# Attention scores in 32-row tiles of TensorE, with their maxima turned on VectorE, in a fused attention and feed-forward block

## The chip, the cores and the metric

The kernel runs on one core of one Trainium2 chip. The metric is the device time of one execution in microseconds, as the median of several.

## What is computed

The input `x` has 16 batch entries of 512 tokens with 128 channels. All is float32.

```python
qkv = layernorm(x) @ qkv_w + qkv_b            # 16 heads of 8 channels
attn = softmax(einsum('bnhd,bmhd->bhnm', q, k) * 8 ** -0.5)
out = einsum('bhnm,bmhd->bnhd', attn, v) @ proj_w + proj_b
x = x + layernorm(out)
h = silu((y @ w1.T) * s1) * ((y @ w2.T) * s2)  # y = layernorm(x); 128 -> 512, ternary weights
h = gelu((h @ h1.T) * sh1)                     # 512 -> 512
h = gelu((h @ h2.T) * sh2)                     # 512 -> 512
x = x + layernorm((h @ w3.T) * s3)             # 512 -> 128
```

## The kernel before

One iteration ("body") is written for batch entry b, and has 64 steps: 16 quarter steps t of four steps i, u = 4t + i. Each of the five engines has its own list, in the same order of bodies and steps, with semaphores between them. In a step TensorE does, in this order:

- **sT** (`transposed_scores`, L479): keys of one 128-token tile against all 512 queries, for one head. Its result goes to one of three PSUM banks, and ScalarE takes the exponential out of it into `probs` (L604).
- **s** (`scores`, L489): queries of one tile against all 512 keys, for one head, six quarter steps ahead of the sT that need it (LEAD). Its only use is the maximum over keys, which VectorE takes (L764). Two PSUM banks.
- **fill** (`fill`): one to three matmuls, or a few transposes, of the rest of the network: the feed-forward layers of the entries b-1, b-2 and b-3 and the projections of b+1 (L381, L397). `FILLS` gives their order and to which of two PSUM banks each goes.

After each quarter step come the **outputs** (`outputs`, L501): probabilities times values (with a column of ones for the sums) for four heads, 16 columns each, at PSUM partitions 0, 32, 64 and 96. Their operands are plain float32; the others are float32r, with each operand split into a high and a low part, so that a product of two takes three terms.

For the scores, `q_rows[:, g]` holds Q's three parts of four heads, 96 rows. `k_rows[:, h]` holds K's for head h in its own 24 of these 96 rows and zeros in the others, so that one product of 96 rows gives one head's scores. Rows 96 to 103 take the negated maxima into the sT product: 8 rows of `q_rows` with the high and low part of each head's maximum per query, and rows of ones in `k_rows` for the head in question. The maxima come as one column per head and query tile; TensorE transposes them (L422, at steps 11, 27, 43 and 59, `MAX_TURNED`) and ScalarE copies them from PSUM to `q_rows` (L524).

All DMAs are issued by SP in one queue, in the order of its `body`: `move_kq` brings a group's Q and K from the split tiles to their rows, `move_o` brings outputs to `o_chan`, and there are the loads of `x_in` and `x_res` and the store of `y_out`. Each waits for its own semaphores, and holds what is behind it.

Of the kernel before, what the change touches and what calls it, by code (L numbers as in the profile page):

```python
# [22 lines left out]
D = C // H  # L23
# [5 lines left out]
QROWS = 3 * 4 * D  # L29
MROWS = 8  # L30
QUARTERS = 4 * G
LEAD = 6
# [7 lines left out]
    [("w3", -3, "act", 1), ("w3T", -3, "dve", 1), ("h2_0", -2, "act", 0), ("xT", 1, "act", 1), ("max1", 0, "act", 1),  # L40
     ("h2_1", -2, "act", 0), ("q", 1, "act", 1), ("proj", -1, "act", 1), ("projT", -1, "dve", 1), ("h2_2", -2, "act", 0),
     ("k", 1, "act", 1), ("max2", 0, "act", 1), ("h2_3", -2, "act", 0), ("x2T", -1, "act", 0), ("v", 1, "dve", 1)]
# [8 lines left out]
MAX_TURNED = {11: 1, 27: 2, 43: 3, 59: 4}  # L51
# [9 lines left out]
def valid(j):  # L61

    return not isinstance(j, int) or 0 <= j < B
# [44 lines left out]
def build(nc, x, qkv_w, qkv_b, proj_w, proj_b, w1_w, w1_s, w2_w, w2_s, h1_w, h1_s, h2_w, h2_s, w3_w, w3_s, out):  # L108
    ctx = ExitStack()
    with ctx:  # L110
# [13 lines left out]
        ones_row = probs[0:1, 0, :, :]  # L124
# [28 lines left out]
        q_split = sb("q_split", [P, 3, N], F32R)  # L153
        k_split = sb("k_split", [P, 3, N], F32R)
        v_tok = sb("v_tok", [P, NT, C])
        maxes = sb("maxes", [P, 2, NT, 4])
        max_split = sb("max_split", [P, 2, NT, MROWS])
# [24 lines left out]
        ones_placed = sem("ones_placed")  # L182
# [22 lines left out]
        max_split_done = sem("max_split_done")  # L205
        o_emptied = sem("o_emptied")
# [47 lines left out]
        def wait_apart(eng, *counts):  # L254
# [9 lines left out]
            eng.wait_ge(consts_pool, 5)  # L264
# [20 lines left out]
        def _(sp):  # L285
# [14 lines left out]
            sp.wait_ge(consts_pool, 5)  # L300
            sp.wait_ge(zeros_dve, 1)
            sp.wait_ge(zeros_pool, 1)
            for i in range(4):
                for row in (QROWS + i, QROWS + 4 + i):
                    sp.dma_start(k_rows[row:row + 1].rearrange("p (g i) n -> p g i n", i=4)[:, :, i, :].bitcast(F32),
                                 ones_row).then_inc(ones_placed, 16)
# [44 lines left out]
        def _(pe):  # L351
            pe.wait_ge(consts_pool, 5)
            pe.wait_ge(w_lo, 1)

            def turn_weights(n, blocks):

                if n == 0:
                    pe.wait_ge(rows_loaded, 16 * 5)
                    for task in ("max3", "k"):
                        wait(pe, emptied["act"], fill_count(0, task, "act"))  # L360
# [544 lines left out]
```

## Time and profile before

| | |
|---|---|
| median of 3 runs | 1626.2 us (1624.8 to 1631.56) |
| span of the profiled execution, first to last instruction | 1621.5 us |
| TensorE matmuls busy | 1471.1 us, 91% |
| VectorE busy | 1212.0 us, 75% |
| ScalarE busy | 1021.5 us, 63% |
| GpSimd busy | 479.0 us, 30% |

The profiled execution has no time of its own beside its span; the median of the runs lies 4.7 us above it. Busy shares are averages over the span. A matmul's record is longer than the time for which it holds the array, since matmuls are pipelined: the distance between two starts tells the latter. PE stands for TensorE's matmuls, PEld for its weight loads, DVE for VectorE, ACT for ScalarE, POOL for GpSimd and SPq for the queue of SP. L479 is line 479 of the kernel.

### The profile page before, as it was taken

What the parts mean: (1) busy time and instruction counts of PE and PEld (TensorE: products, weight loads), DVE (VectorE), ACT (ScalarE), POOL (GpSimd) and SP (SyncE); (2) the same over time, 40 slices, a digit from 0 to 9 for tenths busy, and PEclk for the clock granted to TensorE, in tenths of its full rate; (3) what the DMA queues carried; (4) which work ended last, traced back from release to release, by engine and by line L of the source; (5) the groups of instructions that cost most, each with busy time, mean ns of one, the idle gap of its engine ahead of it and who ended that gap; (6) DMA issues with size and microseconds to landing.
All of it is one profiled execution on the core that took longest, in us unless ns stands there. A gap on an engine that the chain in (4) does not pass through costs nothing. (4 is left out here: it accounts for less than half of the span.)

```text
span 1621.5 us, 24905 instructions
## 1 busy us (share of the span) xinstructions
PE 1471.1 (91%) x7100; PEld 910.5 (56%) x7100; DVE 1212.0 (75%) x2491; ACT 1021.5 (63%) x1642; POOL 479.0 (30%) x618
## 2 busy tenths in 40 slices
PE   3988999999999999999999999999999999998865
PEld 2444655665656566565656655565665656564543
DVE  4888778787878778687877868787787878777332
ACT  0545667676676767666666756667676666767432
POOL 3102223233333323333332323333232333312223
PEclk9999999999999999999999999999999999999977
DMA  5011102111110211111021111102111110100000
GB/s 132 17 37 31 35 20 43 23 40 24 35 29 19 49 23 39 25 38 21 19 49 23 39 23 35 26 19 49 23 39 26 41 25 24 34 15 20 14 1 13
DMA packets 52322, 50.06 MB, mean 31 GB/s; under 512 B 8720, under 2 KB 34704, under 8 KB 52272
## 3 DMA queue, kind: packets, MB, share of 16 engines
q1 hardware_dynamic: 52272, 49.45, 14.1%
q8 instruction: 25, 0.41, 0.1%
q14 instruction: 25, 0.20, 0.0%
HBM read 11.61 MB, written 4.19 MB: 10 GB/s over the span
## 5 line engine op out<-in xcount | busy, mean ns | idle before, releaser
L764 DVE TENSOR_REDUCE maxes<-s_ps 128x1 f32<-128x512 f32 x1024 | 693.4, 683 | 288.8 <-PE s_ps L489 285.1
L604 ACT ACTIVATE probs<-sT_ps 128x512 f32<-128x512 f32 x1024 | 592.7, 599 | 369.6 <-PE sT_ps L479 354.3
L479 PE MATMUL sT_ps<-q_rows,k_rows 104*128 104x512 f32 x1024 | 442.4, 432 | 13.5 <-ACT probs L604 13.5
L489 PE MATMUL s_ps<-k_rows,q_rows 96*128 96x512 f32 x1024 | 423.0, 415 | 21.5 <-DVE maxes L764 15.0
L479 PEld LDWEIGHTS sT_ps<-q_rows,k_rows 104*128 104x128 f32 x1024 | 195.5, 191 | 274.5 <-issue 164.0
L381 PE MATMUL fill_ps<-hid_a,h1T 128*128 128x512 f32 x768 | 240.5, 412 | 44.4 <-DVE hid_a L650 38.3
L501 PE MATMUL o_ps<-probs,v_cols 128*16 128x512 f32 x2048 | 277.1, 614 | 0.3
L381 PE MATMUL fill_ps<-hid_a,h2T 128*128 128x512 f32 x768 | 248.6, 406 | 6.3 <-ACT pre L524 4.7
L489 PEld LDWEIGHTS s_ps<-k_rows,q_rows 96*128 96x128 f32 x1024 | 199.1, 195 | 85.6 <-DVE maxes L764 50.5
L381 PEld LDWEIGHTS fill_ps<-hid_a,h1T 128*128 128x128 f32 x768 | 148.4, 197 | 85.8 <-DVE hid_a L650 44.6
L381 PEld LDWEIGHTS fill_ps<-hid_a,h2T 128*128 128x128 f32 x768 | 141.9, 190 | 39.1 <-ACT pre L524 7.3
L524 ACT ACTIVATE pre<-fill_ps,sh 128x512 f32<-128x512 f32 x128 | 88.0, 687 | 109.0 <-PE fill_ps L381 103.9
L822 POOL TENSOR_TENSOR hid_a<-gated,hid_a 128x512 fp32r<-128x512 f32 x48 | 62.5, 1302 | 184.3 <-DVE hid_a L647 184.3
L822 POOL TENSOR_TENSOR hid_a<-acts,hid_a 128x512 fp32r<-128x512 f32 x32 | 46.6, 1476 | 195.0 <-DVE hid_a L647 195.0
L822 POOL TENSOR_TENSOR hid_b<-acts,hid_b 128x1024 fp32r<-128x1024 f32 x32 | 78.2, 2446 | 86.8 <-ACT hid_b L591 86.8
L813 POOL TENSOR_SCALAR rstd<-mean_var 128x4 f32<-128x4 f32 x64 | 14.5, 227 | 238.7 <-DVE mean_var L628 238.5
L832 POOL TENSOR_TENSOR v_cols<-v_tok,v_bias 128x32 f32<-128x32 f32 x256 | 62.6, 275 | 72.4 <-PE o_ps L501 63.1
L501 PEld LDWEIGHTS o_ps<-probs,v_cols 128*16 128x16 f32 x2048 | 33.5, 94 | 85.1 <-issue 43.1
L381 PE MATMUL fill_ps<-oT,w1T 128*128 128x512 f32 x192 | 58.0, 411 | 16.4 <-POOL oT L819 16.4
L815 POOL TENSOR_TENSOR rstd<-rstd,minus_half 128x4 f32<-128x4 f32 x64 | 67.0, 1046 | 5.3
L529 ACT ACTIVATE acts<-pre 128x1024 f32<-128x1024 f32 x64 | 64.2, 1051 | 0.4
L686 DVE RECIPROCAL o_chan<-o_chan 128x128 f32<-128x128 f32 x64 | 59.8, 939 | 4.1 <-DMA o_chan<-o_group 4.1
(96 smaller groups left out, 1514.2 us busy)
## 6 DMA issues: line engine op xcount, KB each, us to landing
q_rows<-q_split SPq DMA_DIRECT2D x64, 192.0 KB
k_rows<-k_split SPq DMA_DIRECT2D x256, 48.0 KB
o_chan<-o_group SPq DMA_DIRECT2D x256, 32.0 KB
x_in<-in_L_attn_x SPq DMA_DIRECT2D x16, 256.0 KB, 2.7
x_res<-in_L_attn_x SPq DMA_DIRECT2D x16, 256.0 KB, 2.7
out_x<-y_out SPq DMA_DIRECT2D x16, 256.0 KB, 2.7
gated<-in_L_ffn_h_w SPq DMA_DIRECT2D x1, 1024.0 KB, 8.4
acts<-in_L_ffn_h_w SPq DMA_DIRECT2D x1, 1024.0 KB, 10.5
```

What stands on the lines that cost most here:

```text
L381: last = nc.tensor.matmul(bank, w(u), xs(v), start=(a == 0), stop=(a == n - 1))
L479: nc.tensor.matmul(sT_ps[:, sT_bank(u), :], k_rows[0:QROWS + MROWS, h, P * kt:P * kt + P], q_rows[0:QROWS + MROWS, g, :], start=True, stop ...
L489: nc.tensor.matmul(s_ps[:, i % 2, :], q_rows[0:QROWS, g, P * qt:P * qt + P], k_rows[0:QROWS, 4 * g + i, :], start=True, stop=True).then_in ...
L501: last = nc.tensor.matmul(o_ps[32 * i:32 * i + 2 * D, :], v_cols[:, kt, 4 * g + i, :], probs[:, t % 2, i, :], start=(kt == 0), stop=(kt == 3))
L524: nc.scalar.activation(dst, src, ACT.Identity, **kw).then_inc(emptied["act"], 1)
L529: nc.scalar.activation(acts[:, half, :], pre[:, half, :], ACT.Gelu).then_inc(gelu_done, 1)
L604: nc.scalar.activation(probs[:, t % 2, i, :], sT_ps[:, sT_bank(u), :], ACT.Exp, scale=SCALE).then_inc(exp_done, 1)
L686: nc.vector.reciprocal(o_chan[:, 1, part], o_chan[:, 1, part]).then_inc(sums_inverted, 1)
L764: nc.vector.reduce_max(maxes[:, g % 2, qt, i:i + 1], s_ps[:, i % 2, :], AX.X).then_inc(max_done, 1)
L815: pool_ops.tensor_tensor(rstd[ln][:], rstd[ln][:], minus_half[:], ALU.pow).then_inc(rstd_done[ln], 1)
L822: return pool_ops.tensor_tensor(dst[:, 1, part, :], src[:, part, :], dst[:, 0, part, :].bitcast(F32), ALU.subtract)
L832: last = pool_ops.tensor_tensor(v_cols[:, kt, 4 * g:4 * g + 4, 0:2 * D:2], src, bias, ALU.add)
```

## The change

- A head's Q and K rows lie in 32 rows of their own: head i of a group at partitions 32i to 32i+23 of `qk_rows`, its maximum's high and low part at rows 32i+24 and 32i+25. The zeros go. sT is a product of 26 rows, s one of 24, each in one 32-row tile of TensorE. In step i, sT is of head i and s of head i+2 (`SCORED`), so the two lie in different row groups. The step's fill, on all 128 rows, comes behind the two as before.
- The maxima aren't transposed by TensorE any more. VectorE transposes them in 32x32 blocks, SP writes them to HBM (`max_lines`), and two further DMAs bring them to the rows of `qk_rows`. The ScalarE copy goes.
- The scores run eight quarter steps ahead instead of six.
- Q and K are both projected early (steps 12 and 14 instead of 12 and 24), with buffers of their own; K's low part is computed on GpSimd right behind Q's. The order of SP's queue is written anew.
- The initial DMAs of ones go; `qk_rows` is set to ones instead of zeros.

The core of the diff:

```diff
-QROWS = 3 * 4 * D
-MROWS = 8
+HROWS = 32
+QROWS = 3 * D
+MROWS = 2
 QUARTERS = 4 * G
-LEAD = 6
+LEAD = 8
+SCORED = (2, 3, 0, 1)
...
-    + [("max3", 0, "act", 1), ("h1_0", -1, "act", 0), ("h1_1", -1, "act", 0), ("max0", 1, "act", 1),
-       ("h1_2", -1, "act", 0), ("h1_3", -1, "act", 0)]
+    + [("h1_0", -1, "act", 0), ("h1_1", -1, "act", 1), ("h1_2", -1, "act", 0), ("h1_3", -1, "act", 1)]
...
-        k_rows = sb("k_rows", [P, H, N], F32R)
-        q_rows = sb("q_rows", [P, G, N], F32R)
+        qk_rows = sb("qk_rows", [P, G, 2, N], F32R)
...
+        max_turned = sb("max_turned", [P, 2, HROWS])
+        max_lines = nc.dram_tensor("max_lines", (2, 4 * MROWS, N), F32, kind="Internal").ap()
...
-                wait_apart(sp, (k_split_done, j + 1), (sT_done, (j - 1) * 64 + 16 * g + 16))
-                sp.dma_start(q_rows[0:QROWS, g, :].bitcast(F32), q_split[32 * g:32 * g + 32].bitcast(F32)).then_inc(kq_moved[g], 16)
+                wait_apart(sp, (q_split_done, j + 1), (k_split_done, j + 1), (sT_done, (j - 1) * 64 + 16 * g + 16))
                 for i in range(4):
                     h = 4 * g + i
-                    sp.dma_start(k_rows[24 * i:24 * i + 24, h, :].bitcast(F32), k_split[D * h:D * h + D].bitcast(F32)).then_inc(kq_moved[g], 16)
+                    sp.dma_start(qk_rows[HROWS * i:HROWS * i + QROWS, g, :, :].bitcast(F32),
+                                 qk_split[D * h:D * h + D].bitcast(F32)).then_inc(kq_moved[g], 16)
+
+            def write_max(j, g):
+                if not valid(j):
+                    return
+
+                older = (g + 2) % G
+                wait_apart(sp, (max_turned_done, 4 * j + g + 1), (max_moved[older], 32 * (j + g // 2)))
+                sp.dma_start(max_lines[g % 2].rearrange("h (k c n) -> c (h k) n", k=NT, n=HROWS), max_turned[:, g % 2, :]).then_inc(max_written, 16)
+
+            def move_max(j, g):
+                if not valid(j):
+                    return
+
+                wait_apart(sp, (max_written, 16 * (4 * j + g + 1)))
+                lines = max_lines[g % 2].rearrange("(i m) n -> i m n", m=MROWS)
+                for m in range(MROWS):
+                    sp.dma_start(qk_rows[QROWS + m::HROWS, g, 0, :].bitcast(F32), lines[:, m, :]).then_inc(max_moved[g], 16)
...
                 move_kq(b, 3)
+                write_max(b, 1)
                 move_o(b - 1, 3)
+                move_max(b, 1)
                 if valid(b + 2) and (not isinstance(b, int) or b + 2 >= 1):
                     wait_apart(sp, (emptied["act"], fill_count(b, "xT", "act")))
                     sp.dma_start(x_in[:], xr[b + 2]).then_inc(x_in_loaded, 16)
+                write_max(b, 2)
+                if valid(b - 3):
+                    wait_apart(sp, (out_added, b - 2))
+                    sp.dma_start(outr[b - 3], y_out[:]).then_inc(out_stored, 16)
+                move_max(b, 2)
+                move_kq(b + 1, 0)
                 if valid(b):
                     wait_apart(sp, (x_mid_done, b))
                     sp.dma_start(x_res[:], xr[b]).then_inc(x_res_loaded, 16)
-                if valid(b - 3):
-                    wait_apart(sp, (out_added, b - 2))
-                    sp.dma_start(outr[b - 3], y_out[:]).then_inc(out_stored, 16)
-                move_kq(b + 1, 0)
+                move_kq(b + 1, 1)
+                write_max(b, 3)
                 move_o(b, 0)
-                for g in (1, 2):
-                    move_kq(b + 1, g)
-                    move_o(b, g)
+                move_max(b, 3)
+                move_o(b, 1)
+                move_kq(b + 1, 2)
+                write_max(b + 1, 0)
+                move_o(b, 2)
+                move_max(b + 1, 0)
...
-                if u in (12, 24) and valid(b + 1):
+                if u in (12, 14) and valid(b + 1):
                     wait(pe, xT_split, b + 2)
-                    a = u // 24
+                    a = u // 14
                     split_product(begin(b, "qk"[a]), [(lambda u: qkvp[:, u, C * a:C * a + C], lambda v: xT[:, v, :])]).then_inc(fill_done, 1)
-                if u in MAX_TURNED:
-                    g = MAX_TURNED[u]
-                    if valid(b + g // 4):
-
-                        wait(pe, max_split_done, 4 * b + g + 1)
-                        bank = begin(b, f"max{g % 4}")
-                        for k in range(NT):
-                            last = nc.tensor.transpose(bank[0:MROWS, P * k:P * k + P], max_split[:, g % 2, k, :], ident[:])
-                        last.then_inc(fill_done, 1)
...
-                    at = (b - 1, "max0") if g == 0 else (b, f"max{g}")
-                    wait(pe, emptied["act"], fill_count(*at, "act"))
+                    wait(pe, max_moved[g], 32 * (b + 1))
 
                 u = 4 * t + i
                 wait(pe, exp_done, n + 1 - {53: 2, 54: 4, 55: 2, 56: 4}.get(u, 3))
-                nc.tensor.matmul(sT_ps[:, sT_bank(u), :], k_rows[0:QROWS + MROWS, h, P * kt:P * kt + P],
-                                 q_rows[0:QROWS + MROWS, g, :], start=True, stop=True).then_inc(sT_done, 1)
-
-            def scores(b, t, i):
+                rows = slice(HROWS * i, HROWS * i + QROWS + MROWS)
+                nc.tensor.matmul(sT_ps[:, sT_bank(u), :], qk_rows[rows, g, 1, P * kt:P * kt + P],
+                                 qk_rows[rows, g, 0, :], start=True, stop=True).then_inc(sT_done, 1)
+
+            def scores(b, t, place):
                 j, g, qt = score_tile(b, t)
                 if not valid(j):
                     return
-                if qt == 0 and i == 0:
-                    wait(pe, kq_moved[g], 80 * (j + 1))
-                wait(pe, max_done, 64 * j + 16 * g + 4 * qt + i - 1)
-                nc.tensor.matmul(s_ps[:, i % 2, :], q_rows[0:QROWS, g, P * qt:P * qt + P],
-                                 k_rows[0:QROWS, 4 * g + i, :], start=True, stop=True).then_inc(s_done, 1)
+                if qt == 0 and place == 0:
+                    wait(pe, kq_moved[g], 64 * (j + 1))
+                wait(pe, max_done, 64 * j + 16 * g + 4 * qt + place - 1)
+                i = SCORED[place]
+                rows = slice(HROWS * i, HROWS * i + QROWS)
+                nc.tensor.matmul(s_ps[:, place % 2, :], qk_rows[rows, g, 0, P * qt:P * qt + P],
+                                 qk_rows[rows, g, 1, :], start=True, stop=True).then_inc(s_done, 1)
...
+            def maximum(b, t, place):
                 j, g, qt = score_tile(b, t)
                 if not valid(j):
                     return
-                n = 64 * j + 16 * g + 4 * qt + i
+                n = 64 * j + 16 * g + 4 * qt + place
+                i = SCORED[place]
                 dve.wait_ge(s_done, n + 1)
-                nc.vector.reduce_max(maxes[:, g % 2, qt, i:i + 1], s_ps[:, i % 2, :], AX.X).then_inc(max_done, 1)
-                if (qt, i) == (3, 3):
-
-
-                    hi = max_split[:, g % 2, :, 0:4].bitcast(F32R)
+                nc.vector.reduce_max(maxes[:, g % 2, i, qt:qt + 1], s_ps[:, place % 2, :], AX.X).then_inc(max_done, 1)
+                if (qt, place) == (3, 3):
+
+
+                    hi = max_split[:, g % 2, :, 0, :].bitcast(F32R)
                     dve.wait_ge(max_done, n + 1)
                     nc.vector.tensor_scalar(hi, maxes[:, g % 2, :, :], -1.0, None, ALU.mult).then_inc(max_hi_done, 1)
                     dve.wait_ge(max_hi_done, 4 * j + g + 1)
-                    nc.vector.scalar_tensor_tensor(out=max_split[:, g % 2, :, 4:8].bitcast(F32R), in0=maxes[:, g % 2, :, :], scalar=-1.0,
-                                                   in1=max_split[:, g % 2, :, 0:4], op0=ALU.mult, op1=ALU.subtract).then_inc(max_split_done, 1)
+                    nc.vector.scalar_tensor_tensor(out=max_split[:, g % 2, :, 1, :].bitcast(F32R), in0=maxes[:, g % 2, :, :], scalar=-1.0,
+                                                   in1=max_split[:, g % 2, :, 0, :], op0=ALU.mult, op1=ALU.subtract).then_inc(max_split_done, 1)
+                    wait_apart(dve, (max_split_done, 4 * j + g + 1), (max_moved[(g + 2) % G], 32 * (j + g // 2)))
+                    nc.vector.transpose(max_turned[:, g % 2, :], max_split[:, g % 2].rearrange("p i m k -> p (i m k)")).then_inc(max_turned_done, 1)
...
+                    pool.wait_ge(k_hi_done, b + 2)
+                    pool_ops.tensor_tensor(qk_split[:, 1, 1, :], k_full[:], qk_split[:, 0, 1, :].bitcast(F32), ALU.subtract).then_inc(k_split_done, 1)
```

## Rows read from the trace of the kernel before

**Rows 1.** The page: the span and the busy time of each engine.

```profile
span 1621.5 us, 24905 instructions
...
PE 1471.1 (91%) x7100; PEld 910.5 (56%) x7100; DVE 1212.0 (75%) x2491; ACT 1021.5 (63%) x1642; POOL 479.0 (30%) x618
```

**Rows 2.** Busy time per stretch: one body and its densest part (us; counts in brackets).

```profile
core 0: us, PE busy (x) PEld busy (x) DVE busy (x) ACT busy (x) POOL busy (x), PEclk, DMA share, GB/s
677.40:771.60 94.20, 89.46 (x445) 56.38 (x441) 74.20 (x154) 64.47 (x103) 29.56 (x38) 0.98 0.14 31
728.00:744.00 16.00, 15.73 (x77) 10.38 (x74) 14.44 (x25) 14.76 (x26) 5.12 (x7) 1.00 0.17 33
```

**Rows 3.** Instruction groups by form over the whole span (busy us, mean ns | idle before, releaser).

```profile
L764 DVE TENSOR_REDUCE maxes<-s_ps 128x1 f32<-128x512 f32 x1024 | 693.4, 683 | 288.8 <-PE s_ps L489 285.1
...
L501 PE MATMUL o_ps<-probs,v_cols 128*16 128x512 f32 x2048 | 277.1, 614 | 0.3
...
L524 ACT ACTIVATE q_rows<-fill_ps 8x512 fp32r<-8x512 f32 x64 | 37.4, 585 | 31.9 <-PE fill_ps L422 28.2
...
L501 PEld LDWEIGHTS o_ps<-probs,v_cols 128*16 128x16 f32 x2048 | 33.5, 94 | 85.1 <-issue 43.1 <-ACT probs L604 34.4 <-DVE o_group L644 6.5
...
L772 DVE SCALAR_TENSOR_TENSOR max_split<-maxes,max_split 128x16 fp32r<-128x16 f32 x64 | 11.2, 175 | 2.2
```

**Rows 4.** TensorE matmuls in order, one step, the outputs, the next pair (start, us).

```profile
705.60 0.40 PE L479 MATMUL sT_ps<-q_rows,k_rows 104*128 104x512 f32 x1
705.84 0.40 PE L489 MATMUL s_ps<-k_rows,q_rows 96*128 96x512 f32 x1
706.07 0.63 PE L381 MATMUL fill_ps<-hid_a,h2T 128*128 128x512 f32 x2
706.63 1.05 PE L501 MATMUL o_ps<-probs,v_cols 128*16 128x512 f32 x8
707.61 0.50 PE L479 MATMUL sT_ps<-q_rows,k_rows 104*128 104x512 f32 x1
707.95 0.40 PE L489 MATMUL s_ps<-k_rows,q_rows 96*128 96x512 f32 x1
```

**Rows 5.** Weight loads of the last part of the same stretch.

```profile
706.63 0.13 PEld L501 LDWEIGHTS o_ps<-probs,v_cols 128*16 128x16 f32 x8 [0.36 <-ACT probs L604]
707.61 0.19 PEld L479 LDWEIGHTS sT_ps<-q_rows,k_rows 104*128 104x128 f32 x1 [0.85 <-issue]
707.72 0.19 PEld L489 LDWEIGHTS s_ps<-k_rows,q_rows 96*128 96x128 f32 x1
```

**Rows 6.** TensorE, a turn of the maxima followed by the outputs.

```profile
1023.64 0.60 PE L422 MATMUL fill_ps<-ident,max_split 128*8 128x128 f32 x4
1024.17 1.05 PE L501 MATMUL o_ps<-probs,v_cols 128*16 128x512 f32 x8
```

**Rows 7.** TensorE at step 47 of the same body.

```profile
747.13 0.96 PE L381 MATMUL fill_ps<-hid_a,h1T 128*128 128x512 f32 x3 [2.63 <-DVE hid_a L650]
748.02 1.75 PE L501 MATMUL o_ps<-probs,v_cols 128*16 128x512 f32 x8
```

**Rows 8.** Who waited for whom in that body (total us, times, longest).

```profile
PE fill_ps L381 <- DVE hid_a L650: 2.6, 1, 2.6
...
PEld s_ps L489 <- DVE maxes L764: 1.0, 2, 0.8
...
PE sT_ps L479 <- ACT probs L604: 0.8, 2, 0.5
```

**Rows 9.** TensorE before the first transposed score.

```profile
30.97 1.22 PE L489 MATMUL s_ps<-k_rows,q_rows 96*128 96x512 f32 x2 [5.00 <-DMA k_rows<-k_split]
32.55 1.40 PE L489 MATMUL s_ps<-k_rows,q_rows 96*128 96x512 f32 x2 [0.36 <-DVE maxes L764]
```

**Rows 10.** GpSimd, the sum that the DMA queue waits for.

```profile
713.99 1.28 POOL L858 TENSOR_TENSOR x_mid<-o_chan,x_res 128x512 f32<-128x512 f32 x1 [2.53 <-DVE o_chan L633]
```

**Rows 11.** DMA issues: from issue to landing.

```profile
x_res<-in_L_attn_x SPq DMA_DIRECT2D x16, 256.0 KB, 2.7
```

More of the change, by code:

```diff
@@ L205, in build @@
         max_split_done = sem("max_split_done")
+        max_turned_done = sem("max_turned_done")
+        max_written = sem("max_written")
+        max_moved = [sem(f"max_moved{g}") for g in range(G)]
         o_emptied = sem("o_emptied")
@@ L298, in _ @@
             sp.dma_start(acts[:], h2_w.rearrange("(o p) i -> p o i", p=P)).then_inc(rows_loaded, 16)
-            sp.wait_ge(consts_pool, 5)
             sp.wait_ge(zeros_dve, 1)
             sp.wait_ge(zeros_pool, 1)
[L303 to L306, printed above, removed]
             def move_kq(j, g):
@@ L358, in turn_weights @@
                     pe.wait_ge(rows_loaded, 16 * 5)
-                    for task in ("max3", "k"):
-                        wait(pe, emptied["act"], fill_count(0, task, "act"))
+                    wait(pe, emptied["act"], fill_count(0, "k", "act"))
+                    wait(pe, emptied["dve"], fill_count(0, "v", "dve"))
                 if n >= 2:
@@ L532, in empty_h2 @@
                 empty(b, f"h2_{o}", pre[:, o, :], scale=sh2[:, o:o + 1])
-            def empty_maxima(b, g):
-                empty(b, f"max{g}", q_rows[QROWS:QROWS + MROWS, g, :], rows=MROWS)
             def other(b, u):
@@ L551, in other @@
                 if u == 12 and valid(b + 1):
-                    wait(act, xT_split, b + 2)
-                    empty(b, "q", turned[:], bias=qk_bias[:, 0:1])
-                if u in MAX_TURNED:
-                    g = MAX_TURNED[u]
-                    if valid(b + g // 4):
-                        empty_maxima(b, g % 4)
+                    wait(act, q_split_done, b + 1)
+                    empty(b, "q", q_full[:], bias=qk_bias[:, 0:1])
+                if u == 14 and valid(b + 1):
+                    wait(act, k_split_done, b + 1)
+                    empty(b, "k", k_full[:], bias=qk_bias[:, 1:2])
                 if u == 16 and valid(b - 1):
@@ L566, in other @@
                     nc.scalar.activation(x_kept[:], x_mid[:], ACT.Identity).then_inc(x_mid_kept, 1)
-                if u == 24 and valid(b + 1):
-                    wait(act, q_split_done, b + 2)
-                    empty(b, "k", turned[:], bias=qk_bias[:, 1:2])
                 if u == 32 and valid(b - 1):
-                    wait(act, k_split_done, min(b + 2, B) if isinstance(b, int) else b + 2)
+                    wait(act, xT_split, min(b + 2, B) if isinstance(b, int) else b + 2)
                     empty(b, "x2T", turned[:])
@@ L691, in other @@
                     nc.vector.tensor_copy(oT[:, 0, :], o_chan[:, 0, :]).then_inc(o_hi_done, 1)
+                if u == 14 and valid(b + 1):
+                    wait_apart(dve, (emptied["act"], fill_count(b, "q", "act")),
+                               *((kq_moved[g], 64 * (b + 1)) for g in range(G)))
+                    nc.vector.tensor_copy(qk_split[:, 0:2, 0, :], twice(q_full)).then_inc(q_hi_done, 1)
                 if u == 15 and valid(b + 1):
-                    wait_apart(dve, (emptied["act"], fill_count(b, "q", "act")),
-                               *((kq_moved[g], 80 * (b + 1)) for g in range(G)))
-                    nc.vector.tensor_copy(q_split[:, 0:2, :], twice(turned)).then_inc(q_hi_done, 1)
+                    wait_apart(dve, (emptied["act"], fill_count(b, "k", "act")))
+                    nc.vector.tensor_copy(qk_split[:, 0:3:2, 1, :], twice(k_full)).then_inc(k_hi_done, 1)
                 if u in (16, 17) and valid(b - 3):
@@ L789, in _ @@
             normalise(LN_IN, 0, x_in, x_in)
-            nc.vector.memset(k_rows[:, 0:H // 2, :].bitcast(F32), 0.0).then_inc(zeros_dve, 1)
+            nc.vector.memset(qk_rows[:, 0:G // 2].bitcast(F32), 1.0).then_inc(zeros_dve, 1)
             nc.vector.memset(o_ps[:], 0.0).then_inc(zeros_dve, 1)
@@ L880, in _ @@
             inverse_deviation(LN_IN, 0)
-            pool_ops.memset(k_rows[:, H // 2:H, :].bitcast(F32), 0.0).then_inc(zeros_pool, 1)
+            pool_ops.memset(qk_rows[:, G // 2:G].bitcast(F32), 1.0).then_inc(zeros_pool, 1)
             pool.wait_ge(small_loaded, 16 * 8)
```

35 lines of the change are left out of this document (12 added, 23 removed).

## Prediction

> **What bounds the kernel now.** I read the busy shares first. TensorE is busy for 91% of the 1621.5 us, VectorE for 75%, ScalarE for 63% [rows 1]. That suggests TensorE, but its ends are modelled, so the second view is one steady body (64 steps, one batch entry), from 677.4 to 771.6: 94.2 us, with VectorE busy for 74.2 and ScalarE for 64.5 [rows 2]. Sixteen such bodies make 1507 of the 1621.5 us. The third view is TensorE's order of starts. A step has one sT, one s and one to three fills, and starts follow each other by 0.23 to 0.24 us (705.60, 705.84, 706.07) [rows 4]: a matmul of 512 columns holds the array for p = 0.235 us, whether it uses 96, 104 or 128 rows. Weight loads are hidden behind the matmul before.
>
> Last come the waits. TensorE stands still in few places of the body: 2.6 us for hid_a's low part (L650) at step 47, 1.0 and 0.8 us for maxima and probabilities [rows 8]; with smaller ones I take some 7 of the 94 us. Step 47 ends the one stretch where TensorE isn't what bounds: from 728 to 744 VectorE is busy for 14.44 and ScalarE for 14.76 of 16 us [rows 2]. So what TensorE gains or loses counts nearly in full outside steps 36 to 47, and hardly inside.
>
> **What a change of tile shape costs.** The outputs (128 rows by 16 columns, in four column tiles) already alternate with full matmuls. Two fills start at 706.07, so the second would release the array at 706.54; the outputs begin at 706.63, d = 0.09 us later. On the way back, the eight outputs run as two rounds of four; the record ends at 707.68, and a single one lasts 0.60 [rows 3], so the second round began at 707.08, 0.45 after the first, and streams until about 707.52. The load of the next sT begins at 707.61, again 0.09 later [rows 4, 5]. Only then is it loaded, in the open: the next load starts at 707.72, l = 0.11 later, and the next matmul 0.34 after sT's instead of 0.235 [rows 4, 5]. So a change of shape costs d = 0.09 to empty the array, and l = 0.11 more when 128 columns of weights must be loaded behind it: 0.20 us.
> The Trainium skill, "TensorEngine Tiling (Array Packing)", Key Properties, says that changing the tiling mode drains TensorE. The trace agrees for column tiles with its 0.09; no row here shows a row tile. By that rule the cost holds for 32-row tiles too, by its absence the sum would be the first rival's.
>
> **TensorE's sum, per body.** The new score matmuls have 26 and 24 rows, in row group i and i+2: the first matmuls of that height, so their price is bounded from both sides. Nothing at all below, as between full matmuls; 0.20 per change above, as at the outputs. I take 0.20, the row nearest in kind.
> - The pair side by side: s starts a few ns behind sT, and 0.235 becomes 0.01: -0.225 in each of 64 steps.
> - 45 steps come behind a full fill and have one behind them: +0.20 to enter, +0.20 to leave, so 0.40 - 0.225 = +0.175 each: +7.9 us.
> - 16 steps come behind outputs, whose change is paid today: +0.20 to leave, -0.225: -0.4 us.
> - Steps 30, 31 and 43 have no fill between them and the next pair or outputs: one entry and one exit for 30 and 31, one entry for 43; 0.60 - 3 x 0.225: -0.1 us.
> - Turning the maxima on TensorE goes: four transposes from 1023.64, and 0.09 before the outputs at 1024.17 are the emptying: 0.44 us [rows 6], four times: -1.8 us.
> TensorE's stream: +5.6 us.
>
> **What the rest takes back.** Of the ordinary steps 8 lie in steps 36 to 47, where VectorE and ScalarE set the pace: 8 x 0.175 = 1.4 is covered; step 43's maxima weren't worth their 0.44 there either. VectorE's two maxima operations (0.175 each [rows 3]) leave this stretch for step 47, as the scores now lead by 8 quarter steps and not 6: -0.35. The waits for maxima and probabilities, 1.8 us [rows 8], arise where TensorE had run ahead: I take 1.2 off. Sum: 5.6 - 1.4 + 0.4 - 0.35 - 1.2 = +3.1. The wait of 2.6 us at step 47 shrinks with it (counted above), and behind it the clock fell: the outputs at 748.02 last 1.75 instead of 1.05 us, as at 1.2 GHz for part of them [rows 7]. A shorter wait may keep 2.4 GHz: 0.7 at most, half of it taken. And emptying an array filled 32 rows deep may take less than one filled 128 deep: a third of 0.09 on 61 exits, 1.8 at most, of which I take 0.8. Together +1.9 per body, x 16 = +31 us.
>
> **The other engines and queues.** VectorE gets four transposes of 128x32 a body, about 0.2 us each by the 0.175 of its neighbour [rows 3]; hidden outside the dense stretch. ScalarE loses four of 0.585 us [rows 3]; it isn't the bound except in that stretch. K's copy, cast and split go from step 24 to 14, with buffers of their own; they are the same instructions, and a group's Q and K now go in four transfers of the same bytes instead of five. On GpSimd K's subtraction (1.28 us, as x_mid's sum of the same size) comes ahead of y_out and x_mid; GpSimd idled 2.53 us before x_mid [rows 10], so both stay in time. The h1 fills alternate between two banks instead of sharing one; TensorE hardly waited for that, and I cost it at nothing.
> The maxima now go by SBUF, HBM, SBUF: one write and two reads in SP's queue. A transfer lands in 2.7 us [rows 11], so the chain takes some 6 us. A group's maxima are ready at step 16g - 17 and wanted at 16g: 17 steps x 94.2/64 = 25 us. What stands ahead of them in SP's queue: for group 3 the load of x_res, which waits for x_mid (714.0, step 26 [rows 10]) while the write is possible only from step 31; for the others an o_group copy at step 4, 37 or 53, with 11 steps or 16 us left. Hidden, with 10 us of cover.
> At the start eight more scores go ahead of the first sT. A pair of them takes 32.55 - 30.97 = 1.58 us [rows 9]: +6.3 us. The eight transfers of ones and half of the zeroing ahead of k_rows go, for which I allow -2. The last body has eight fewer: 8 x 0.235 and part of VectorE's work, -3. Together +1.
>
> **Result.** 1621.5 + 31 + 1 = 1653.5 for the span. The median of the runs, 1626.2, is 4.7 over the profiled span; the same added gives 1658.
>
> **Rivals.**
> 1. *The array isn't emptied for row tiles, or weights are led in regardless: faster.* For it: all these tiles have 128 columns, and only the column tiles of the outputs were seen to cost. Against it: full matmuls have their loads led in behind the one before, and the sT behind the outputs had not, though nothing that the trace names held it ("issue") [rows 5]. If only the load is hidden, a change costs 0.09: 45 x (0.18 - 0.225) + 16 x (0.09 - 0.225) - 0.4 - 1.8 = -6.4 a body, less a fifth for waits: 1540. If nothing is paid, 64 x 0.225 + 1.8 = 16.2 go from TensorE; then VectorE's 74 us bind, and with its present 90% in the dense part (14.44 of 16) a body takes 83: 1626 - 16 x 11 = 1450. It decides once a change costs under 0.12 us (0.24 against 0.225 a step).
> 2. *The two loads of a pair go one after the other.* A 128-column load takes 0.11, so each entry would be 0.11 longer: 61 entries less 11 covered ones, 5.5 a body, +88: 1746. Against it: eight 16-column loads of the outputs take 0.13 together where one takes 0.094 [rows 3, 5]; one after the other at 0.014 each they would reach 0.19.
> 3. *The maxima come late.* If the way through HBM and SP's queue took over 25 us, TensorE would stand at steps 16, 32, 48 and 0; 3 us in each of 64 groups would be +190. Only unexpected queueing speaks for it. Small overruns: 1700.
>
> **Chances.** The forecast 0.55, with 1630 to 1690 as its own range; rival 1 0.28 (half 1540, half 1450); rival 2 0.09; rival 3 0.08. A measurement of this kernel tells about 0.5%, 8 us, from no change. The forecast's case puts 0.03 below and 0.09 within that, 0.43 above. So faster 0.31, same 0.09, slower 0.60. The range leaves out 1450 (0.14) and the far side of rivals 2 and 3 (0.05): 1515 to 1750.
>
> **What would show it.** Right: gaps of 0.3 us between a fill and the next sT's load, and between s and the next fill's load; sT and s starting within 0.02 us; no TensorE wait for the DMA of maxima; a shorter wait at step 47; steps 48 to 63 longer than today. Wrong: the load of a fill beginning during the pair (rival 1), s starting 0.11 behind sT (rival 2), "<-DMA qk_rows" as TensorE's releaser (rival 3), or a granted clock clearly below today's 0.98 in the steady part [rows 2], which would add to any of them.

## The result, and the profile after

The changed kernel takes 1825.9 us (1817.3 to 1843.7, 4 runs) beside 1628.9 us for the kernel before (1624.8 to 1633.8): a ratio of 1.122, 95% interval 1.115 to 1.128. Forecast were 1658 us and 1515 to 1750. The sign was right, the size was not: about 30 us were forecast and 197 came. Where one run of a variant below took over 1.5% longer than the fastest of the same kernel, at a lower clock, the median given is that of the others.

The page of the changed kernel, beside [rows 1]: span, busy times, and the TensorE clock in 40 slices, in tenths.

```profile
span 1828.9 us, 24879 instructions
...
PE 1698.9 (93%) x6844; PEld 737.3 (40%) x6844; DVE 1248.6 (68%) x2555; ACT 999.0 (55%) x1578; POOL 478.4 (26%) x617
...
PEclk9865689989879997977977997896877968998988
```

TensorE is as full as before, and its clock is not: 0.854 on the mean of the span, where the kernel before had 0.976. The digits come and go, so the next view is by bodies. From one first sT to the next, three of the fifteen take 96.6 to 97.0 us, the first 92.2, and the others 99.8 to 112.7. Here are one undisturbed body and one slow one, beside the 94.2 us of [rows 2], then steps 27 to 36 of the same two bodies, and last the two stretches of the slow body in which the clock is low.

```profile
core 0: us, PE busy (x) PEld busy (x) DVE busy (x) ACT busy (x) POOL busy (x), PEclk, DMA share, GB/s
989.70:1086.60 96.90, 92.92 (x431) 40.78 (x427) 76.83 (x159) 62.89 (x99) 29.82 (x38) 0.98 0.15 31
764.40:877.10 112.70, 109.94 (x431) 46.86 (x427) 77.40 (x159) 63.22 (x99) 29.78 (x38) 0.80 0.13 27
1029.00:1046.00 17.00, 15.63 (x75) 6.97 (x76) 11.28 (x30) 12.71 (x19) 3.41 (x7) 0.90 0.25 52
804.00:825.00 21.00, 20.84 (x70) 8.99 (x70) 10.74 (x28) 12.12 (x18) 3.41 (x7) 0.52 0.19 41
804.70:825.10 20.40, 20.24 (x67) 8.70 (x67) 10.04 (x26) 11.78 (x17) 3.41 (x7) 0.50 0.18 41
842.20:866.10 23.90, 23.26 (x63) 8.74 (x63) 8.48 (x15) 6.67 (x11) 3.27 (x6) 0.50 0.11 22
```

The undisturbed body has a clock of 0.98 and is 2.7 us over the old one; the slow one has 0.80 and is 18.5 us over. VectorE's and ScalarE's work is the same in both. In the slow body the low clock covers steps 27 to 36, where it is 0.52, against 0.90 at the same place of the undisturbed one. A second low stretch begins behind the standing at step 47 and lasts until step 56.

**What a change of shape costs.** TensorE's matmuls and weight loads at full clock, beside [rows 4, 5]:

```profile
1017.28 0.50 PE L492 MATMUL sT_ps<-qk_rows 26*128 26x512 f32 x1
1017.29 0.50 PE L504 MATMUL s_ps<-qk_rows 24*128 24x512 f32 x1
1017.71 0.73 PE L405 MATMUL fill_ps<-hid_a,h2T 128*128 128x512 f32 x2
1018.38 0.50 PE L492 MATMUL sT_ps<-qk_rows 26*128 26x512 f32 x1
1018.38 0.50 PE L504 MATMUL s_ps<-qk_rows 24*128 24x512 f32 x1
```

```profile
1017.28 0.18 PEld L492 LDWEIGHTS sT_ps<-qk_rows 26*128 26x128 f32 x1 [0.36 <-ACT probs L612]
1017.28 0.18 PEld L504 LDWEIGHTS s_ps<-qk_rows 24*128 24x128 f32 x1
1017.71 0.30 PEld L405 LDWEIGHTS fill_ps<-hid_a,h2T 128*128 128x128 f32 x2 [0.24 <-issue]
1018.38 0.18 PEld L492 LDWEIGHTS sT_ps<-qk_rows 26*128 26x128 f32 x1 [0.37 <-issue]
```

sT and s start together: 3 or 4 ns apart in over 900 of the trace's 1024 pairs, and so in these rows 0.00 or 0.01. Their loads start together too. The fill's load starts 0.43 behind them: 0.11 for their own loads, 0.235 of streaming and 0.09 to empty the array. Two fills later the next pair begins, 1.10 us after the last. In [rows 4] a step with two fills took 706.54 - 705.60 = 0.94. So the two changes of shape cost 0.39 (two times 0.09 to empty and 0.11 to load), the pair saves 0.235 of streaming, and the step is longer by 0.16; +0.175 was forecast.

**What the low clock costs.** The same kind of step (three 128-column products as its fill), at the low clock, and the place where the clock is high again; then at full clock in another body:

```profile
817.50 0.79 PE L492 MATMUL sT_ps<-qk_rows 26*128 26x512 f32 x1
817.50 0.79 PE L504 MATMUL s_ps<-qk_rows 24*128 24x512 f32 x1
818.22 0.90 PE L405 MATMUL fill_ps<-qkvp,xT 128*128 128x128 f32 x3
819.05 0.79 PE L492 MATMUL sT_ps<-qk_rows 26*128 26x512 f32 x1
...
824.14 1.41 PE L405 MATMUL fill_ps<-oT,w2T 128*128 128x512 f32 x3
825.48 0.49 PE L492 MATMUL sT_ps<-qk_rows 26*128 26x512 f32 x1
825.48 0.50 PE L504 MATMUL s_ps<-qk_rows 24*128 24x512 f32 x1
825.91 0.50 PE L405 MATMUL fill_ps<-oT,w1T 128*128 128x512 f32 x1
```

```profile
1037.33 0.49 PE L492 MATMUL sT_ps<-qk_rows 26*128 26x512 f32 x1
...
1037.75 0.55 PE L405 MATMUL fill_ps<-qkvp,xT 128*128 128x128 f32 x3
1038.23 0.50 PE L492 MATMUL sT_ps<-qk_rows 26*128 26x512 f32 x1
```

A step takes 1.55 instead of 0.90 us. TensorE doesn't stand still meanwhile; it has only the pair, 50 of 128 rows, and a short fill. Ahead of the pair at 825.48, the first with the short records again, lie steps 35 and 36, whose fills are three products of 512 columns on 128 rows each.

The group of VectorE, beside [rows 3]:

```profile
L773 DVE TENSOR_REDUCE maxes<-s_ps 128x1 f32<-128x512 f32 x1024 | 695.9, 685 | 430.0 <-PE s_ps L504 424.7
...
L779 DVE TENSOR_SCALAR max_split<-maxes 128x16 fp32r<-128x16 f32 x64 | 24.6, 384 | 2.2
...
L784 DVE STREAM_TRANSPOSE max_turned<-max_split 128x32 f32<-128x32 f32 x64 | 13.6, 212 | 6.0
...
L781 DVE SCALAR_TENSOR_TENSOR max_split<-maxes,max_split 128x16 fp32r<-128x16 f32 x64 | 11.2, 175 | 2.2
...
L779 DVE TENSOR_SCALAR max_split<-maxes x64: 174/175/1186, 44.3 to 1673.1; 128x16 fp32r<-128x16 f32 x64
```

The last row has the instances of L779 (min/median/max, ns). The mean of 384 is no growth of all of them: 49 still take 175 ns, and twelve, one in most bodies, take 1178 to 1186 (three lie between). Each of the twelve starts 0.12 us behind GpSimd's subtraction for Q's low part and ends 0.03 us behind its end.

No wait of TensorE for the maxima's DMA is in the trace.

### The profile page after: what moved, and what is told of

Same layout as the page of the kernel before. It is cut to its first block, busy times and chain, and to the rows that moved or that the text cites. A ratio compares the mean times of both kernels' runs of the same rounds, so it can differ in the third digit from the quotient of the medians.

```text
span 1828.9 us, 24879 instructions
## 1 busy us (share of the span) xinstructions
PE 1698.9 (93%) x6844; PEld 737.3 (40%) x6844; DVE 1248.6 (68%) x2555; ACT 999.0 (55%) x1578; POOL 478.4 (26%) x617
## 4 chain that ended last, share of the span: by engine, by line
PE 75%; DVE 11%; issue 7%; ACT 4%; POOL 2%; DMA 1%; DVEq 0%; SPq 0%; POOLq 0%; ACTq 0%
PE fill_ps L405 36%; PE sT_ps L492 20%; PE o_ps L516 15%; DVE maxes L773 3%; DVE hid_a L658 2%; PE s_ps L504 2%; PE fill_ps L421 2%; DVE gated L747 2%; ACT acts L544 1%; DVE hid_a L655 1%; ACT L544 1%; ACT probs L612 1%; POOL oT L829 1%; POOL rstd L825 1%; DVE gated L740 0%
## 5 line engine op out<-in xcount | busy, mean ns | idle before, releaser
L504 PE MATMUL s_ps<-qk_rows 24*128 24x512 f32 x1024 | 556.1, 569 | 24.4 <-DVE maxes L773 14.9
L492 PE MATMUL sT_ps<-qk_rows 26*128 26x512 f32 x1024 | 544.1, 559 | 4.1 <-ACT probs L612 3.1
L492 PEld LDWEIGHTS sT_ps<-qk_rows 26*128 26x128 f32 x1024 | 199.2, 205 | 527.3 <-issue 357.0
L516 PE MATMUL o_ps<-probs,v_cols 128*16 128x512 f32 x2048 | 334.8, 732 | 0.0
L405 PE MATMUL fill_ps<-hid_a,h1T 128*128 128x512 f32 x768 | 290.3, 481 | 38.4 <-DVE hid_a L658 35.2
L405 PE MATMUL fill_ps<-hid_a,h2T 128*128 128x512 f32 x768 | 288.8, 459 | 5.4 <-ACT pre L539 4.7
L504 PEld LDWEIGHTS s_ps<-qk_rows 24*128 24x128 f32 x1024 | 204.6, 207 | 57.4 <-DVE maxes L773 46.7
L405 PEld LDWEIGHTS fill_ps<-hid_a,h2T 128*128 128x128 f32 x768 | 133.3, 196 | 95.7 <-issue 75.3
L405 PE MATMUL fill_ps<-oT,w1T 128*128 128x512 f32 x192 | 76.3, 515 | 9.5 <-POOL oT L829 8.1
L740 DVE SCALAR_TENSOR_TENSOR gated<-fill_ps,s_half,pre 128x512 f32<-128x512 f32 x64 | 47.9, 749 | 34.1 <-PE fill_ps L405 32.9
L405 PE MATMUL fill_ps<-oT,w2T 128*128 128x512 f32 x192 | 69.1, 472 | 0.5 <-DVE gated L740 0.5
```

Of the source, the lines that this page charges most:

```text
L405: last = nc.tensor.matmul(bank, w(u), xs(v), start=(a == 0), stop=(a == n - 1))
L492: nc.tensor.matmul(sT_ps[:, sT_bank(u), :], qk_rows[rows, g, 1, P * kt:P * kt + P], qk_rows[rows, g, 0, :], start=True, stop=True).then_in ...
L504: nc.tensor.matmul(s_ps[:, place % 2, :], qk_rows[rows, g, 0, P * qt:P * qt + P], qk_rows[rows, g, 1, :], start=True, stop=True).then_inc( ...
L516: last = nc.tensor.matmul(o_ps[32 * i:32 * i + 2 * D, :], v_cols[:, kt, 4 * g + i, :], probs[:, t % 2, i, :], start=(kt == 0), stop=(kt == 3))
L740: nc.vector.scalar_tensor_tensor(out=gated[:, o, :], in0=fill_ps[:, bank_of(f"up{o}"), :], scalar=s2_half[:, o:o + 1], in1=pre[:, o, :], o ...
```

## Experiments

Two theories on the low clock. Theory 1: the tiles themselves are to blame, through the emptying and loading at each change of shape (1a) or through the few rows in use (1b). Theory 2: the low clock comes from TensorE's waits, above all the long one at step 47, and the tiles only bring it about. The maxima's new way is a third suspect. Before took 1632 to 1634 us beside these runs; each ratio is to it.

**two_steps.** Sketch of the edit:

```diff
-    for i in range(4): transposed_scores(b, t, i); scores(b, t, i); fill(b, 4 * t + i)
+    for first in (0, 2):
+        for i in (first, first + 1): transposed_scores(b, t, i); scores(b, t, i)
+        for i in (first, first + 1): fill(b, 4 * t + i)
```

> The changed kernel with its order on TensorE regrouped: sT and s of two steps (four different row groups), then the fills of both steps. Theory 1 (the array is emptied and reloaded twice a step, and this, with few rows in use, makes the chip grant the low clock): half of the changes of shape go; at full clock a pair of steps saves 0.40 us of emptying and loading and 0.225 of streaming, some 15 us a body less waits, so bodies of 83 to 88 us, a granted clock above 0.93 and 1450 to 1520 us. Theory 2 (the low clock comes from TensorE's waits for VectorE, at step 47 above all): the waits grow, the clock stays near 0.85 and the time is above 1600.

1644.5 us, ratio 1.007 (1.004 to 1.009), clock 0.914, bodies of 91.1 to 95.7 us behind the first two. It is 181 us better than the changed kernel, but neither theory's numbers came: theory 1 wanted 1450 to 1520 us, theory 2 a clock near 0.85. Its waits say what took over:

```profile
PEld s_ps L504 <- DVE maxes L775: 154.7, 206, 1.7
...
PE s_ps L504 <- DVE maxes L775: 80.0, 133, 1.4
```

Both score banks must be free at one time. Its matmuls stand for 80 us waiting for maxima (15 in the changed kernel), its loads for 155 (47). The two overlap, so the 235 us of the later expectation, their sum, counts most of the standing twice.

**full_height.**

```diff
-    rows = slice(HROWS * i, HROWS * i + QROWS + MROWS)   # and QROWS for s
+    rows = slice(0, P)                                   # for both; qk_rows set to 0 at the start
```

> The changed kernel with both score matmuls on all 128 rows, at the same places of the order. It leaves out the separation of the heads (four heads are summed) and the maxima (their factor is zero). Theory 1: no change of shape outside the outputs, the clock is back near 0.97, bodies of 92 to 94 us, 1590 to 1620 us. Theory 2: the clock stays below 0.9, as the order, the waits and the queue are those of the changed kernel, and the time above 1700.

1624.6 us, 0.995 (0.993 to 0.997), clock 0.968, 5 us over the range for theory 1. With order, queues, VectorE's work and the standing at step 47 (2.67 us) all kept, the whole loss is gone. The tiles are its cause, and the maxima's new way isn't; theory 2 without tiles fails.

**tiny_tile.**

```diff
+    nc.tensor.matmul(s_ps[:, i % 2, 0:8], q_rows[0:3 * D, g, P * qt:P * qt + P],    # 3 * D = 24
+                     k_rows[0:3 * D, 4 * g + i, 0:8], start=True, stop=True)
     nc.tensor.matmul(s_ps[:, i % 2, :], q_rows[0:QROWS, ...
```

> The kernel before with one product of 24 rows by 8 columns ahead of each s, into the bank that s then overwrites: two changes of shape per step, all large matmuls on 96 to 128 rows as before. It computes the same. Theory 1a (emptying and loading is what lowers the clock): two changes of 0.20 us in each step, +24 to 28 us a body at full clock, and a granted clock below 0.9: 2050 to 2300 us. Theory 1b (few rows in use lower the clock, not the emptying): the clock stays above 0.95 and the time is 1960 to 2050 us. Theory 2: as 1b. If row tiles cost no change of shape: under 1750 us.

1985.7 us, 1.216 (1.212 to 1.220), clock 0.953. Its matmuls at full clock, and below them the first two bodies and the fifth to fourteenth, each in one stretch:

```profile
742.97 0.40 PE L381 MATMUL fill_ps<-hid_a,h1T 128*128 128x512 f32 x1
743.21 0.39 PE L479 MATMUL sT_ps<-q_rows,k_rows 104*128 104x512 f32 x1
743.53 0.27 PE L489 MATMUL s_ps<-k_rows,q_rows 24*128 24x8 f32 x1
743.73 0.50 PE L491 MATMUL s_ps<-k_rows,q_rows 96*128 96x512 f32 x1
744.07 0.62 PE L381 MATMUL fill_ps<-hid_a,h1T 128*128 128x512 f32 x2
744.53 0.40 PE L479 MATMUL sT_ps<-q_rows,k_rows 104*128 104x512 f32 x1
```

```profile
56.20:305.80 249.60, 246.65 (x836) 123.14 (x834) 134.61 (x255) 92.70 (x156) 26.90 (x48) 0.73 0.10 20
535.50:1667.50 1132.00, 1120.83 (x5054) 640.47 (x5050) 754.75 (x1540) 651.92 (x1030) 293.85 (x380) 1.00 0.12 26
```

The small product starts 0.32 behind sT (0.235, and 0.09 to empty), s follows 0.20 later (0.11 of which is the small product's load), and the fill 0.34 behind s (0.11 is the open load of s). A step with two fills takes 744.53 - 743.21 = 1.32 instead of 0.94. Changes of shape cost what the outputs showed, for row tiles too. Between full fills they don't lower the clock: bodies of 113.2 us with a clock of 1.00, so theory 1a fails for the steady part. It doesn't fail for the first two bodies, which lack many of the fills: there the clock is 0.73, where the kernel before has 0.99.

**maxima_alone.** The kernel before, with VectorE's transposes, the way through HBM, LEAD = 8 and the new SP order, and scores as before. For want of space Q and K share a buffer, and K is projected at step 20.

> The kernel before with all of the change but the tiles: maxima transposed on VectorE and led in by DMA, scores eight quarter steps ahead, no maxima on TensorE or ScalarE, the new order of SP; scores stay on 96 and 104 rows, K is projected at step 20. Both theories on the loss: this part isn't its cause. TensorE saves 1.8 us a body, of which 1.3 count: 1595 to 1615 us, clock 0.97. If the way of the maxima through HBM is part of the loss: above 1640, with TensorE waiting for the DMA at steps 0, 16, 32 or 48.

1653.1 us, 1.012 (1.009 to 1.015), clock 0.957: a miss by 40 us. In the medians of its trace over the bodies, step 47 takes 6.9 instead of 5.5 us and step 48 2.3 instead of 1.3; TensorE arrives there 0.3 us earlier and VectorE doesn't, and the clock behind it is low for longer. No wait for the DMA of maxima. Why it is 28 us above full_height wasn't separated; the late K is one difference of the two.

**half_height.** Both matmuls on 64 rows, in the two halves of the array: same places, same pairs, all rows in use.

```diff
-    rows = slice(HROWS * i, HROWS * i + QROWS + MROWS)   # and QROWS for s
+    rows = slice(64 * (i // 2), 64 * (i // 2) + 64)      # for both; i = SCORED[place] for s; qk_rows set to 0 at the start
```

> The changed kernel with sT and s on 64 rows each, in the two halves of the array: the same order, the same side by side, the same changes of shape, but all rows in use while the pair streams. It leaves out the separation of the heads (two are summed) and the maxima (their factor is zero). Theory 1b (few rows in use lower the clock): the clock is above 0.95, each body is near the 96.6 to 97 us of the changed kernel's undisturbed ones, 1655 to 1690 us. Theory 1a (it is the emptying, or the pairs themselves): the clock is as in the changed kernel, 0.85 to 0.87, above 1780 us.

1708.2 us, 1.046 (1.043 to 1.049), clock 0.950. A pair and one body:

```profile
1206.24 0.50 PE L492 MATMUL sT_ps<-qk_rows 64*128 64x512 f32 x1
1206.24 0.50 PE L504 MATMUL s_ps<-qk_rows 64*128 64x512 f32 x1
1206.67 0.96 PE L405 MATMUL fill_ps<-hid_a,h1T 128*128 128x512 f32 x3
1207.56 0.49 PE L492 MATMUL sT_ps<-qk_rows 64*128 64x512 f32 x1
1207.57 0.49 PE L504 MATMUL s_ps<-qk_rows 64*128 64x512 f32 x1
```

```profile
1016.10:1113.80 97.70, 93.29 (x431) 41.13 (x427) 77.02 (x159) 62.55 (x99) 29.84 (x38) 0.98 0.14 31
```

The pair is timed as in the changed kernel (fill 0.43 behind it, next pair 1.32 after the last with three fills; 1.32 at these steps there too). What differs is the rows in use, and the data: 118 us and a clock of 0.95 instead of 0.85. This is 1b, though the time is 18 us above its range. The data is the rival that this run leaves; low_s, on real data, takes it up.

**low_s.** The kernel before with s on 24 rows: `q_rows[0:24, ...]` and `k_rows[0:24, ...]`.

> The kernel before with s on 24 rows in place of 96, at the same place and not beside another: two changes of shape per step as in tiny_tile, without its small product. It leaves out three of four heads' scores when the maxima are taken. Theory 1b: with the same changes of shape as tiny_tile, which held 0.953, the clock falls below 0.9 and the time is above 2050 us. Theory 1a: as tiny_tile, clock about 0.95, 1960 to 1990 us.

2077.5 us at a clock of 0.920; the second run took 2134 at 0.858. One run gives no interval. Beside tiny_tile it has the same two changes of shape and one product less per step, and is 92 us slower. From the fourth body on, bodies take 111.7 to 114.7 us, or 126.3 with a clock of 0.86; tiny_tile's take 113.2 at 1.00. At full clock it is thus 1.5 us a body faster, and the low clock, 30.7 us long from step 34 on in the slow bodies, turns that round. Few rows on the same data bring the low clock back; the clock fell less than to the 0.9 expected.

**before_act and two_steps_act.** The copy of o_ps to o_group moves from VectorE to ScalarE, in the kernel before and in two_steps.

> The kernel before with the same move of the output copy to ScalarE. There VectorE binds in steps 36 to 47 alone, where one of the four copies lies (step 37), and ScalarE is as full there (14.76 of 16 us): within 0.5% of before, 1622 to 1636 us. If VectorE matters more than that: below 1610 us.

> two_steps with the copy of the outputs out of PSUM on ScalarE instead of VectorE (four of 0.68 us a body). In two_steps TensorE waited 235 us for maxima, so VectorE sets its pace: 2 to 3 us less a body, 1590 to 1620 us, if the clock stays at 0.91 or rises. If the low clock and not VectorE is what holds two_steps: 1630 to 1645 us.

before_act: 1623.6 us, 0.994 (0.992 to 0.996), as expected. two_steps_act: 1649.3 us, 1.010 (1.008 to 1.012), no gain: a miss, and near the number for the low clock. VectorE's total doesn't set two_steps' pace, then. It may be the time at which it comes to the two banks, or the clock; no run tells.

**before_late, before_both, after_late.** One instruction of VectorE had stood out: the subtraction of hid_a's last low part. All instances in the kernel before (min/median/max, ns):

```profile
L650 DVE TENSOR_TENSOR hid_a<-acts,hid_a x32: 681/684/694, 214.1 to 1583.8; 128x512 fp32r<-128x512 f32 x32
L650 DVE TENSOR_TENSOR hid_a<-gated,hid_a x16: 691/2715/2811, 185.6 to 1562.6; 128x512 fp32r<-128x512 f32 x16
```

The same size takes four times as long where GpSimd's subtraction for hid_b (2.5 us) has begun 0.1 to 0.36 us before it, which is so in fifteen of the sixteen. In one instance of the changed kernel GpSimd's began 0.41 us behind VectorE's, and VectorE's took 0.69 us all the same:

```profile
1700.07 0.69 DVE L658 TENSOR_TENSOR hid_a<-gated,hid_a 128x512 fp32r<-128x512 f32 x1
...
1700.48 2.54 POOL L832 TENSOR_TENSOR hid_b<-acts,hid_b 128x1024 fp32r<-128x1024 f32 x1 [0.73 <-ACT hid_b L599]
```

GpSimd's result is needed 17 steps later, and is made to wait:

```diff
                 if valid(b - 2):
+                    if valid(b - 1):
+                        pool.wait_ge(hid_lo_dve, 3 * (b - 1) + 1)
                     for half in (0, 1):
                         pool.wait_ge(last_hi_done, 4 * (b - 2) + 2 * half + 2)
```

> The kernel before with one wait more on GpSimd: its subtraction for hid_b (128x1024, beside which VectorE's last subtraction for hid_a takes 2.72 us where others of its size take 0.68) starts only when that is done. If the wait at step 47 comes from the two running side by side: VectorE's 0.68 again, 2 us less standing per body and no clock drop behind it, 1585 to 1605 us. If the length has another cause: 1625 to 1640 us.

> before_late with the output copy on ScalarE as in before_act, which ran at 0.994. If both add up: 1575 to 1595 us. If the copy's gain was only a shorter wait at step 47: as before_late.

> The changed kernel with the same wait on GpSimd. If the few rows lower the clock by themselves (theory 1b): the drop behind step 47 goes or shortens, the one of steps 27 to 35 stays; clock 0.86 to 0.92, 1740 to 1800 us. If the standing at step 47 is what starts the low clock (theory 2): clock above 0.95, below 1680 us.

before_late takes 1575.4 us, 0.965 (0.963 to 0.967), 10 us better than the range, which beats both kernels by one wait. The instruction in it, and one body:

```profile
L650 DVE TENSOR_TENSOR hid_a<-gated,hid_a x16: 691/693/694, 185.0 to 1518.1; 128x512 fp32r<-128x512 f32 x16
```

```profile
663.40:754.00 90.60, 87.89 (x445) 55.70 (x442) 72.15 (x154) 64.49 (x103) 29.50 (x38) 1.00 0.15 32
```

90.6 us with a clock of 1.00 throughout: the standing at step 47 went from 2.6 to 0.6 us, and the drop behind it is gone. before_both: 1578.9, 0.967 (0.965 to 0.969). That lies in both ranges, but above before_late: nothing was added, so the copy's gain is gone with the long standing. after_late: 1726 us (1713 to 1732; a fourth run took 1753, with which the median is 1729), ratio 1.056 to 1.062, clock 0.927 in the profiled run and 0.900 and 0.918 in the others. The wait saves 100 us here, 59 in the kernel before, and 57 and 58 in full_height and half_height (below), which have all rows in use. In the medians of the bodies the slow steps 27 to 34 are as fast as at full clock again. So the standing at step 47 also has a part in the low clock, and with few rows a larger one: a part of theory 2 holds. 92 us over before, and 151 over before_late, remain.

**half_late and full_late.** half_height and full_height with the same wait.

> half_height with the wait on GpSimd of after_late: the changed kernel without its few rows and without the long standing at step 47. Left is what the changes of shape cost by themselves. It leaves out the separation of the heads (two are summed) and the maxima. Theory 1b, with both a few rows and the standing as causes of the low clock: clock above 0.97, bodies of 94 to 96 us, 1630 to 1660 us, so that 70 to 100 us of after_late's 1729 are the rows. If the standing alone was the cause: no faster than after_late by more than 20 us.

> full_height with the wait on GpSimd: the changed kernel's order and queues without changes of shape, few rows or the long standing at step 47. It leaves out the separation of the heads (four are summed) and the maxima. half_late took 1650 us. If the changes of shape cost what the sum said when nothing covers them (+7.4 us a body on TensorE, less a third that VectorE covers): 70 to 90 us under half_late, 1560 to 1580 us. If emptying and loading are mostly covered: above 1600 us.

half_late: 1650.0 us, 1.011 (1.007 to 1.015), clock 0.972. full_late: 1567.1 us, 0.961 (0.958 to 0.964), clock 0.986. Both as expected. A body of each, half_late's first, at a clock of 1.00:

```profile
506.90:601.10 94.20, 91.75 (x431) 40.70 (x427) 76.05 (x159) 62.55 (x99) 29.71 (x38) 1.00 0.15 32
848.00:937.70 89.70, 85.94 (x429) 53.92 (x425) 75.04 (x159) 61.94 (x100) 29.80 (x38) 1.00 0.16 34
```

**two_late.** two_steps with the wait.

> two_steps with the wait on GpSimd. In two_steps VectorE's maxima, not TensorE, set the pace, with 92.4 us a body at best. If the standing at step 47 started its low clock too: clock above 0.95, 1570 to 1600 us, level with before_late's 1575. If the two score banks bind: above 1610 us.

1619.3 us, 0.992 (0.989 to 0.995), clock 0.918. It beats the kernel before by 0.8%, not before_late, and keeps its low clock without the long standing: that alternative failed. The time fits the one for the banks; which of the two, the clock or the banks, holds it wasn't separated.

**The account.** In medians (us), with the 2.6 us standing at step 47, and with GpSimd's wait, which leaves 0.6 of it:

| step of the change | 2.6 us standing | 0.6 us standing |
|---|---|---|
| kernel before | 1632 | 1575 |
| all but the tiles (full_height, full_late) | 1625: -7 | 1567: -8 |
| changes of shape, all rows in use (half_height, half_late) | 1708: +84 | 1650: +83 |
| few rows in use (changed kernel, after_late) | 1826: +118 | 1726: +76 |

The third row was measured twice and is the same. In the median body it is 4.4 us both times, from 93.3 to 97.7 and from 89.7 to 94.1, so 71 us of 16 bodies; the other 12 or 13 lie in the first and last bodies, where the clock of the tiles is lower too. The last row is the clock's, but for the data, which differs too: where the clock is high, the changed kernel's bodies (96.6 to 97.0 us at 0.98) are no longer than half_height's (97.7 at 0.98).

## Why the prediction was wrong

- **Cost of a change of shape: right.** 0.09 to empty and 0.11 to load, read from the column tiles of the outputs, held for row tiles; the step came out at +0.16 for +0.175. The rule of the Trainium skill ("TensorEngine Tiling (Array Packing)", Key Properties) that a change of mode drains TensorE holds here too, with 0.09 us.
- **Loads and matmuls of a pair side by side: right.** They start within 0.01 us. Rival 2 is out, and so is rival 1, as no load was led in ahead. The Trainium skill, "TensorE: Matmul & The Clock Gate", Part 3, gives starts about 4 ns apart for different row groups; the trace has 3 or 4 in most pairs.
- **The maxima by DMA: right.** TensorE never waited for them. VectorE's transpose took 0.212 for 0.2. That one of the four L779 of a body would meet GpSimd's subtraction and take 1.18 us instead of 0.175 had no term.
- **What the rest takes back: too much, by about 46 us.** The terms of the tiles come to 5.6 + 1.8 - 1.4 - 1.2 - 0.8 - 0.35 = 3.65 a body, 58 us; full_height to half_height is 84. In the median body 4.4 of the 7.4 that stood ahead of these deductions were left. Of the 1.4 in the dense stretch about 0.5 came through all the same (steps 36 to 48 rose from 23.5 to 24.0 us), and the two lines that took more had nothing to them: emptying 26 rows took the same 0.09, and the clock behind step 47 fell as before, the step rising from 5.5 to 6.5 us.
- **What the maxima's way saves: too much as well, part of the same 46 us.** Its terms come to -1.8 + 0.4 - 0.35 = -1.75, -28 us; full_height is at -7. The four turns are gone there, with 0.45 us each, also the one at step 43. But "VectorE's maxima operations leave this stretch for step 47: -0.35" brought 0.03: hid_a's low part is done 18.76 us after the start of step 36, and in the kernel before 18.80. So TensorE, which arrives earlier, stands until the same moment, and the clock behind it is low for longer (steps 47 and 48 together rise from 7.7 to 8.2 us). A body of 96.9, near the forecast 96.1, is no proof of these terms: three of fifteen bodies were like that, and half_height's median body at the same clock took 97.7.
- **The clock: the step that failed.** The prediction's sum was made at full clock. The clock entered it once, as a gain behind step 47, and once more as something that "would add to any of them", without a price or a chance. It was the largest term: 118 of 197 us with the standing at step 47. [rows 7] show outputs at 1.75 instead of 1.05 us after one standing of 2.6 us; over the trace, the clock falls there in eight of the first fifteen bodies. That, and a change that leaves more of the array empty in every step, called for a rival of its own, with a chance. No row of the kernel before could size it. What the changed kernel shows would have: 20 us of a body at half the clock, as above, are 10 us a body and 160 in all, and 1658 would have been 1818; that this is near 1826 is worked out after the fact.

## What to carry to other kernels

Small tiles in a stream of full-height matmuls paid twice here: 0.20 us for each change of shape that loads 128 columns, so that a pair side by side (0.225 saved) didn't pay for two changes, and a clock that fell where few rows worked. Group what shares a shape (two_steps took 181 us off, though it didn't beat the kernel before), and price the clock as a term of its own wherever a kernel already loses it somewhere. And look for an instruction whose longest instance is a multiple of its shortest: here one wait on another engine was worth 3.5%, where the best part of the change (full_height) was worth 0.5%. A mean hides such instances, so look at the longest.

## What the runs showed that was not expected

- The granted clock stays at 1.2 GHz over stretches in which TensorE is busy without a break (20.84 of 21 us at 0.52), when these hold pairs on 26 and 24 rows with short fills. On 64 rows each, with the same timing, it mostly stays at 2.4 GHz (0.95 over the span).
- Changes of shape alone can do it too, where fills are few: tiny_tile's first two bodies run at 0.73, the fifth to fourteenth at 1.00. What few rows and emptying have in common is that less of the array works; that this is the cause is argued, not measured. How the long standing at step 47 adds to it stays open as well.
- A 128x512 subtraction on VectorE takes 0.69 us alone and 2.72 us when a 128x1024 one on GpSimd has begun just before it; making the latter wait brings 0.69 in all sixteen instances. A 128x16 operation of 0.175 us took 1.18 when a GpSimd subtraction had begun 0.12 us before it.
- Cutting a standing of 2.6 us to 0.6 saves the kernel before 59 us in 16 bodies, 3.7 each: 1.7 more than the standing lost, and the clock behind it stays high.
